# A graph-attention layer on one core: the channel Gram band in blocks of 64, and the odd keys' move first in its slot

## The chip, the cores and the metric

One NeuronCore of a Trainium2 chip runs the whole layer in one launch. The metric is the device time of one execution in microseconds; the median of the runs counts.

## The reference, cut to what matters

```python
B, C, H, W = (16, 256, 64, 32); HID = C // 8          # n = h * w = 2048 pixels
alpha = _bn_relu(einsum('bchw,oc->bohw', x, wa), ...)  # queries, HID channels
sigma = _bn_relu(einsum('bchw,oc->bohw', x, ws), ...)  # keys, HID channels
att = einsum('bkn,bkm->bnm', af, sf)
att = softmax(where(adj, att, NEG), axis=2)            # adj: the 8 neighbours of a pixel
h_s = einsum('bnm,bcm->bcn', att, xf)
Gc = einsum('bcn,bdn->bcd', xf, xf)                    # channel Gram
catt = softmax(where(cadj, Gc, NEG), axis=2)           # cadj: channels c-1 and c+1
h_p = einsum('bcd,bdn->bcn', catt, xf)
out = (1 - gama) * x + gama * elu(h_s + h_p)
```

Of the Gram matrix only the entries next to the diagonal are used. All data is fp32.

## The kernel before, in words

An image (one of 16 in the batch) is cut into four quarters of 16 rows of pixels; a quarter of an image is a step, and the main loop has one slot t per step, with q = t mod 4. Channels sit two to a partition: channel 2p + h is half h of partition p. The work of several steps overlaps in a slot, each engine having its own order, written out by hand, and semaphores between them.

TensorE (PE) in slot t first transposes the probabilities of step t-1 (line 542, tile `tr`). In even slots it makes the scores of two steps (tile `score`). Between that and the two phases of the z sums of step t-1 (`z_sums`, tile `z`, which multiplies probabilities with x by key) one job for the next image is fitted into each slot: slot 0 projects the odd keys, slot 1 the queries, slot 2 the even keys (all into the bank `gb`), and slot 3 makes the Gram band of the next image, also into `gb`. After the z sums of slot 3 a one-column matmul shifts one side of the band by a partition (`shift_gram`). All matmuls but the shift and the transposes are issued by one helper, line 467.

Every projection in `gb` has to be moved out by ScalarE (ACT) with batch norm and ReLU before the next one may write there: `move_odd` (line 268), `move_query` (263) and `move_even` (273). PE's `project_query` waits for `odd_out`, which `move_odd` raises. In slot 1 ACT's order is: two `exp_z` of step t-2 (line 307), `move_probs` of step t-1 (291), `move_odd`, two `weigh_own` (300), the four exponentials of the scores (280), `move_query`.

The Gram band sums over all pixels. Array `upper` holds x by key: 17 groups of up to 128 pixels on the partitions, 256 channels each, ordered so that columns 0 to 127 are channels 0, 2, 4, ... and columns 128 to 255 are channels 1, 3, 5, ... For one block of even channels the matmul has those columns as weights, and as moving data the odd channels beside them: as many as the block has, and one ahead. An fp32 matmul stands in the trace as two matmul records and two weight loads.

VectorE (DVE) in slot 3 takes the maxima of the scores, then waits for `gram_done` and picks the two diagonals and a copy out of the band with constant masks (`gram_pick`, lines 399 to 404), then does two `mix_channels` (382) and the normalisation of the probabilities (369, 373), for which the next slot's transposes wait. In slot 0 it makes the channel softmax from the band (408 to 420).

SyncE (SP) issues all of the large transfers in one queue: x (two images ahead), x by neighbour channel (`near`, one image ahead), x by key (`upper`, two buffers) and the stores. The second half of `upper` for image b+1 is issued in slot 1 of image b, after the first z phase of that slot, and the Gram band in slot 3 waits for it.

Of the kernel before, what the change touches and what calls it, by code (L numbers as in the profile page):

```python
# [7 lines left out]
HID = C // 8  # L8
P = 128
# [11 lines left out]
BLENDS = 4  # L21
NEG = -9000000000000000.0
TOP = 3.0e38
BAND = HID + 1
SHIFT = 64
SIDES, PAIRS, POWERS = 68, 72, 76
EVEN, ODD = 5 * KEYS, 4 * KEYS
HALVES = N // 2

# [2 lines left out]
C_BAND = 2 * P  # L32
C_END = C_BAND + 3 * BAND
C_MASK = C_END + 4
# [5 lines left out]
def graph_attention(nc, x, x_t, x_near, w_t, vectors, constants, out):  # L40
# [15 lines left out]
    with ctx:  # L56
# [12 lines left out]
        const = sb("const", [P, C_ALL])  # L69
# [12 lines left out]
        probs_t = [sb(f"probs_t{i}", [P, GQ * P]) for i in range(2)]  # L82
        band = sb("band", [P, 3, BAND])
        gram = sb("gram", [P, 1])
# [10 lines left out]
        gb = bank("gb")  # L95
# [163 lines left out]
        @block.scalar  # L259
        def _(act):  # L260
            def move_query(b):
                act.wait_ge(query_done, b + 1)
                nc.scalar.activation(query[b % 2][:, :], projections(b)[0][:, :], ACT.Relu, bias=bn[:, 7, 0:1],
                                     scale=bn[:, 6, 0:1]).then_inc(query_out, 1)

            def move_odd(b):
                act.wait_ge(odd_done, b + 1)
                nc.scalar.activation(key[b % 2][:, EVEN:EVEN + ODD], projections(b)[1][:, 0:ODD], ACT.Relu,  # L268
                                     bias=bn[:, 7, 1:2], scale=bn[:, 6, 1:2]).then_inc(odd_out, 1)

            def move_even(b):
                act.wait_ge(even_done, b + 1)
                nc.scalar.activation(key[b % 2][:, 0:EVEN], projections(b)[2][:, 0:EVEN], ACT.Relu,
                                     bias=bn[:, 7, 1:2], scale=bn[:, 6, 1:2]).then_inc(even_out, 1)

            def exp_scores(s):
                act.wait_ge(max_done, s + 1)
                for v in range(GQ):
                    at = score[s % 2][:, v * WIN:(v + 1) * WIN]
                    last = nc.scalar.activation(at, at, ACT.Exp, bias=neg_max[s % 2][:, v:v + 1], scale=-1.0, accum_out=row_sum[s % 2][:, v:v + 1])  # L280
                last.then_inc(exp_done, 1)

            def exp_gram(b):
                act.wait_ge(gram_ready, b + 1)
                nc.scalar.activation(powers, gram_d[:, :, :], ACT.Exp).then_inc(gram_exp, 1)

            def move_probs(s):
                act.wait_ge(pt_done, s + 1)
                if s >= 2:
                    act.wait_ge(z_done, s - 1)  # L290
                nc.scalar.activation(probs_t[s % 2][:, :], tr[:, :], ACT.Copy).then_inc(pt_out, 1)  # L291

            def weigh_own(s, h):
                b, q = s // QUARTERS, s % QUARTERS
                act.wait_ge(catt_done, b + 1)
                if s < 2:
                    act.wait_ge(z_open, 1)
                if s >= 2:
                    act.wait_ge(elu_done, 2 * (s - 2) + h + 1)
                nc.scalar.activation(z[s % 2][h][:, :], xs[b % XBUFS][:, 1 - h, cols(q)], ACT.Identity,  # L300
                                     scale=catt[:, h, 1 - h:2 - h], bias=1.0).then_inc(product_done, 1)

            def exp_z(s, h):
                act.wait_ge(z_done, s + 1)
                if s >= 2:
                    act.wait_ge(blend_done, s - 1)
                nc.scalar.activation(elu[s % 2][:, h, :], z[s % 2][h][:, :], ACT.Exp, bias=-1.0)\  # L307
                    .then_inc(ez_done, 1)

            act.dma_start(vec[:, :], vectors).then_inc(vec_in, 16)  # L310
            act.dma_start(wt[:, :, :], w_t).then_inc(wt_in, 16)
            act.wait_ge(bn_var, 1)
            nc.scalar.activation(bn[:, 1, :], bn[:, 0, :], ACT.Sqrt).then_inc(bn_root, 1)
            nc.scalar.activation(warm[:, :], bn[:, 0, 0:1], ACT.Exp)
            act.wait_ge(bn_done, 1)
            move_query(0)
            move_odd(0)
            move_even(0)
            for t in range(STEPS + 2):
                b, q = t // QUARTERS, t % QUARTERS  # L320
                ahead = b + 1 < B
                if q == 3 and ahead:
                    move_even(b + 1)
                for h in range(HALF):
                    if real(t - 2):
                        exp_z(t - 2, h)
                if q == 0 and b < B:
                    exp_gram(b)
                if real(t - 1):
                    move_probs(t - 1)  # L330
                if q == 1 and ahead:
                    move_odd(b + 1)
                for h in range(HALF):
                    if real(t):
                        weigh_own(t, h)
                if real(t):
                    exp_scores(t)
                if q == 1 and ahead:
                    move_query(b + 1)

        @block.vector
        def _(dve):
# [54 lines left out]
            def gram_pick(b):  # L397
                dve.wait_ge(gram_done, b + 1)
                then(nc.vector.tensor_tensor(band[:, :, :], const[:, C_BAND:C_BAND + 3 * BAND]
                                             .rearrange("p (l k) -> p l k", l=3),  # L400
                                             gb[:, 0:BAND].unsqueeze(1).to_broadcast([P, 3, BAND]),
                                             ALU.mult))
# [3 lines left out]
            def gram_softmax_in(b):  # L406
                dve.wait_ge(shift_done, b + 1)
                nc.vector.tensor_tensor(gb[:, PAIRS:PAIRS + 3], gb[:, SIDES:SIDES + 3], const[:, C_END:C_END + 3], ALU.add)
                then(nc.vector.tensor_tensor(gb[:, PAIRS + 3:PAIRS + 4], gb[:, SHIFT:SHIFT + 1],
                                             const[:, C_END + 3:C_END + 4], ALU.add))  # L410
# [54 lines left out]
        def _(pe):  # L465
            def mm(o, l, r, start, stop, **kw):
                return nc.tensor.matmul(o, l, r, start=start, stop=stop, skip_group_check=True, **kw)  # L467
# [35 lines left out]
            def gram_band(b):  # L503
                if b > 0:
                    pe.wait_ge(even_out, b + 1)
                for i in range(2):
                    pe.wait_ge(upper_in[b % 2][i], 16 * (b // 2 + 1))
                for g in range(GROUPS + 1):
                    keys = upper[b % 2][0:P if g < GROUPS else KEYS, g, :]
                    for blk in range(P // HID):  # L510
                        mine, other = blk * HID, P + blk * HID - 1
                        last = mm(gb[mine:mine + HID, 0:BAND], keys[:, mine:mine + HID], keys[:, other:other + BAND],
                                  g == 0, g == GROUPS, tile_position=(0, mine))
                last.then_inc(gram_done, 1)

            def shift_gram(b):
                pe.wait_ge(gram_side, b + 1)
                mm(gb[:, SHIFT:SHIFT + 1], const[:, C_DOWN:C_DOWN + P], gram[:, 0:1], True, True)\
                    .then_inc(shift_done, 1)
# [55 lines left out]
            for i in range(2):  # L575
                for h in range(HALF):
                    last = mm(z[i][h][:, :], zeros_b[:, 0:P], zeros_b[:, :], True, True)
# [3 lines left out]
            for t in range(STEPS + 1):  # L581
                b, q = t // QUARTERS, t % QUARTERS
                ahead = b + 1 < B
# [20 lines left out]
def shape_constants():  # L604

    import numpy as np
    const = np.zeros((P, C_ALL), np.float32)
    i = np.arange(P)
    const[i, C_ID + i] = 1.0
    const[i[1:], C_DOWN + i[:-1]] = 1.0  # L610
    const[i, C_BAND + i % HID] = 1.0
    const[0, C_BAND] = 0.0
    for n in range(1, 3):
        const[i, C_BAND + n * BAND + i % HID + 1] = 1.0
    const[0, C_END] = NEG
    const[P - 1, C_END + 3] = NEG
    kind, query_row, query_col = i // KEYS, (i // W) % 2 + 1, i % W
    key_row, key_col = np.arange(WIN) // W, np.arange(WIN) % W
    key_row = (key_row + 2 * kind[:, None]) % 4
    di = abs(query_row[:, None] - key_row)  # L620
    dj = abs(query_col[:, None] - key_col)
    near = (di <= 1) & (dj <= 1) & ~((di == 0) & (dj == 0))
    for n in range(3):
        inside = np.ones((P, WIN), bool)
        if n == 0:
            inside &= ~((kind[:, None] == 0) & (key_row == 0))
        if n == 2:
            inside &= ~((kind[:, None] == 1) & (key_row == 3))
        const[:, C_MASK + n * WIN:C_MASK + (n + 1) * WIN] = np.where(near & inside, 0.0, NEG)
    return const  # L630
# [28 lines left out]
```

## Time and profile before

| | |
|---|---|
| median of 2 runs | 479.09 us (476.71 to 481.47) |
| profiled execution | 480.42 us |
| its span, first to last instruction | 478.6 us |
| mean granted TensorE clock | 0.862 of full speed |
| busy: PE / DVE / ACT / POOL | 82% / 65% / 64% / 61% |
| instructions | 16523, of these PE 2 x 6576 |
| moved by DMA | 137.84 MB, mean 288 GB/s |

The span is what the profile's times count from; about 2 us lie around it. The granted clock is TensorE's share of its full 2.4 GHz. Busy shares are means over the whole run; the image-long stretches and the chain of waits tell more.

### The profile page before, as it was taken

How to read it: one execution, taken by the hardware profiler on the slowest of the kernel's cores; microseconds unless marked ns; L12 is line 12 of the kernel's file. 1: busy time of each engine (PE TensorE's matmuls, PEld its weight loads, DVE VectorE, ACT ScalarE, POOL GpSimd, SP SyncE). 2: the span in 40 equal slices, each digit the busy share in tenths (PEclk: the TensorE clock that was granted, in tenths of full speed). 3: DMA queues.
4: the chain of work that ended last, by engine and by line, in shares of the span. 5: the costliest groups of instructions: out<-in, count | busy, mean ns of one | idle time of the engine just before them, and what ended most of it. 6: DMA issues, size and time to landing. Idle time of an engine off the chain costs nothing.

```text
span 478.6 us, 16523 instructions
## 1 busy us (share of the span) xinstructions
PE 391.8 (82%) x6576; PEld 292.4 (61%) x6576; DVE 313.4 (65%) x1072; ACT 306.0 (64%) x900; POOL 291.5 (61%) x198
## 2 busy tenths in 40 slices
PE   4879897868988987868888888797888889788794
PEld 1438476556765756556675756566575666657683
DVE  1157865646687767574765877575678585757774
ACT  2247774836878575674756777483678767667662
POOL 2006866655777656673766777374677766657761
PEclk8759897977999889898968999796899998889757
DMA  8899988878999989896998999887799998957213
GB/s 276 344 357 307 384 286 301 280 258 268 318 368 325 313 283 380 236 330 229 312 333 244 352 339 351 273 294 268 254 333 353 337 300 279 342 159 276 79 62 134
DMA packets 40623, 137.84 MB, mean 288 GB/s; under 512 B 3297, under 2 KB 3681, under 8 KB 36449
## 3 DMA queue, kind: packets, MB, share of 16 engines
q1 hardware_dynamic: 40256, 136.71, 82.7%
q8 instruction: 52, 0.85, 0.7%
q14 instruction: 27, 0.21, 0.1%
q10 hardware_dynamic: 288, 0.07, 0.1%
HBM read 103.21 MB, written 33.55 MB: 286 GB/s over the span
## 4 chain that ended last, share of the span: by engine, by line
PE 58%; DMA 13%; issue 12%; ACT 8%; DVE 8%; SPq 0%; ACTq 0%; DVEq 0%
PE z L467 31%; PE gb L467 19%; DMA upper<-x_t_dram 11%; PE score L467 5%; PE tr L542 3%; DVE elu L388 3%; ACT elu L307 2%; ACT score L280 2%; DMA x<-x_dram 2%; ACT key L268 2%; DVE probs L373 2%; ACT probs_t L291 2%; DVE z L382 1%; ACT z L300 1%; DVE row_inv L369 0%
## 5 line engine op out<-in xcount | busy, mean ns | idle before, releaser
L467 PE MATMUL z<-probs_t,upper 64*128 64x128 f32 (+1 forms) x2304 | 195.7, 307 | 28.5 <-issue 23.7
L467 PEld LDWEIGHTS z<-probs_t,upper 64*128 64x128 f32 x2304 | 176.0, 213 | 65.0 <-issue 49.0
L242 POOL TENSOR_SCALAR elu<-elu,vec,mix 128x1024 f32<-128x1024 f32 x62 | 74.0, 1194 | 159.7 <-DVE elu L388 159.7
L246 POOL TENSOR_TENSOR blend<-elu,blend 128x1024 f32<-128x1024 f32 x62 | 146.1, 2357 | 9.5 <-POOL elu L242 0.4
L307 ACT ACTIVATE elu<-z 128x512 f32<-128x512 f32 x128 | 69.5, 595 | 115.8 <-PE z L467 115.8
L388 DVE SCALAR_TENSOR_TENSOR elu<-elu,z 128x512 f32<-128x512 f32 x124 | 79.5, 682 | 66.5 <-ACT elu L307 66.5
L467 PE MATMUL gb<-x,wt 128*32 128x256 f32 (+2 forms) x720 | 77.2, 555 | 20.6 <-ACT key L268 20.0
L280 ACT ACTIVATE score<-score,neg_max 128x128 f32<-128x128 f32 x256 | 87.0, 342 | 10.9 <-DVE neg_max L364 10.8
L300 ACT ACTIVATE z<-x,catt 128x512 f32<-128x512 f32 x128 | 83.9, 697 | 14.6 <-DVE catt L420 14.4
L382 DVE SCALAR_TENSOR_TENSOR z<-near,catt,z 128x512 f32<-128x512 f32 x128 | 90.3, 750 | 3.4 <-ACT z L300 3.4
L236 POOL TENSOR_SCALAR blend<-x,mix 128x1024 f32<-128x1024 f32 x64 | 72.0, 1126 | 7.5 <-DMA x<-x_dram 7.5
L364 DVE CUSTOM_DVE_ANT_0 score<-score,const 128x128 f32<-128x128 f32 x256 | 66.4, 321 | 5.9 <-PE score L467 5.9
L542 PE MATMUL tr<-const,probs 128*128 128x128 f32 x256 | 45.0, 302 | 9.8 <-DVE probs L373 9.0
L280 ACT ACTIVATION_READ_ACCUMULATOR score<-score,neg_max 128x1 f32 x256 | 53.0, 207 | 0.0
L467 PEld LDWEIGHTS gb<-x,wt 128*32 128x32 f32 x720 | 21.0, 121 | 47.7 <-ACT key L268 23.7
L373 DVE TENSOR_TENSOR probs<-score,row_inv 128x512 f32<-128x512 f32 x64 | 44.3, 692 | 2.4 <-DVE row_inv L369 0.3
L467 PE MATMUL score<-key,query 32*64 32x128 f32 x1024 | 43.0, 309 | 2.6 <-issue 2.6
L291 ACT ACTIVATE probs_t<-tr 128x512 f32<-128x512 f32 x64 | 38.3, 598 | 5.8 <-PE tr L542 5.4
L542 PEld LDWEIGHTS tr<-const,probs 128*128 128x128 f32 x256 | 30.2, 154 | 16.0 <-DVE probs L373 14.2
L467 PEld LDWEIGHTS score<-key,query 32*64 32x64 f32 x1024 | 33.2, 151 | 9.0 <-issue 9.0
L467 PE MATMUL gb<-upper 128*32 128x33 f32 (+1 forms) x2176 | 27.4, 204 | 12.6 <-DMA upper<-x_t_dram 7.5
L364 DVE DVE_READ_ACCUMULATOR2_ANT neg_max<- 128x1 f32 x256 | 36.1, 141 | 0.0
(49 smaller groups left out, 139.5 us busy)
## 6 DMA issues: line engine op xcount, KB each, us to landing
x<-x_dram SPq DMA_DIRECT2D x32, 1024.0 KB, 8.2
near<-x_near_dram SPq DMA_DIRECT2D x64, 512.0 KB, 6.8
out_dram<-blend SPq DMA_DIRECT2D x62, 512.0 KB, 7.2
upper<-x_t_dram SPq DMA_DIRECT2D x16, 1152.0 KB, 6.4
upper<-x_t_dram SPq DMA_DIRECT2D x16, 1024.0 KB, 7.3
out_dram<-blend SPq DMA_DIRECT2D x4, 256.0 KB, 2.0
const<-constants_dram SPq DMA_DIRECT2D x1, 243.5 KB, 12.8
const<-constants_dram SPq DMA_DIRECT2D x1, 128.0 KB, 2.2
```

The lines of the kernel that those rows point to most:

```text
L236: nc.gpsimd.tensor_scalar(blend[s % BLENDS][:, :, :], xs[b % XBUFS][:, :, cols(q)], mix[:, 0:1], 0.0 if s < TAIL else mix[:, 1:2], ALU.mul ...
L242: nc.gpsimd.tensor_scalar(elu[s % 2][:, :, :], elu[s % 2][:, :, :], vec[:, V_GAMA:V_GAMA + 1], mix[:, 1:2], ALU.mult, ALU.add).then_inc(ga ...
L246: nc.gpsimd.tensor_tensor(blend[s % BLENDS][:, :, :], elu[s % 2][:, :, :], blend[s % BLENDS][:, :, :], ALU.add).then_inc(blend_done, 1)
L280: last = nc.scalar.activation(at, at, ACT.Exp, bias=neg_max[s % 2][:, v:v + 1], scale=-1.0, accum_out=row_sum[s % 2][:, v:v + 1])
L300: nc.scalar.activation(z[s % 2][h][:, :], xs[b % XBUFS][:, 1 - h, cols(q)], ACT.Identity, scale=catt[:, h, 1 - h:2 - h], bias=1.0).then_in ...
L307: nc.scalar.activation(elu[s % 2][:, h, :], z[s % 2][h][:, :], ACT.Exp, bias=-1.0)\
L364: last = nc.vector.tensor_tensor_reduce(at, at, mask, -1.0, TOP, ALU.add, ALU.min, neg_max[s % 2][:, v:v + 1])
L373: nc.vector.tensor_tensor(probs[s % 2][:, :, :], score[s % 2][:, :].rearrange("p (v m) -> p v m", m=WIN), row_inv[s % 2][:, :].unsqueeze(2 ...
L382: nc.vector.scalar_tensor_tensor(zh[:, :], near[b % 2][:, q, h, :], catt[:, h, h:h + 1], zh[:, :], ALU.mult, ALU.add).then_inc(mix_done, 1)
L388: nc.vector.scalar_tensor_tensor(to, elu[s % 2][:, h, :], 1.0, z[s % 2][h][:, :], ALU.min, ALU.max).then_inc(elu_done, 1)
L467: return nc.tensor.matmul(o, l, r, start=start, stop=stop, skip_group_check=True, **kw)
L542: last = nc.tensor.transpose(tr[:, v * P:(v + 1) * P], probs[s % 2][:, v, :], ident)
```

## The change

The Gram band is made in two blocks of 64 channels in place of four of 32. For each of the 17 groups there are two matmuls (64 weight columns, 65 moving columns) and not four (32 and 33), the masks get 65 columns each, and the places in the bank behind the band move up by 32. Apart from that, ACT's `move_odd` stands first in slot 1 and not between `move_probs` and `weigh_own`.

```diff
-BAND = HID + 1
-SHIFT = 64
-SIDES, PAIRS, POWERS = 68, 72, 76
+BLOCK = 64
+BAND = BLOCK + 1
+SHIFT = 96
+SIDES, PAIRS, POWERS = 100, 104, 108
...
             for t in range(STEPS + 2):
                 b, q = t // QUARTERS, t % QUARTERS
                 ahead = b + 1 < B
+                if q == 1 and ahead:
+                    move_odd(b + 1)
                 if q == 3 and ahead:
                     move_even(b + 1)
...
                 if real(t - 1):
                     move_probs(t - 1)
-                if q == 1 and ahead:
-                    move_odd(b + 1)
                 for h in range(HALF):
...
-                    for blk in range(P // HID):
-                        mine, other = blk * HID, P + blk * HID - 1
-                        last = mm(gb[mine:mine + HID, 0:BAND], keys[:, mine:mine + HID], keys[:, other:other + BAND],
+                    for blk in range(P // BLOCK):
+                        mine, other = blk * BLOCK, P + blk * BLOCK - 1
+                        last = mm(gb[mine:mine + BLOCK, 0:BAND], keys[:, mine:mine + BLOCK], keys[:, other:other + BAND],
                                   g == 0, g == GROUPS, tile_position=(0, mine))
...
-    const[i, C_BAND + i % HID] = 1.0
+    const[i, C_BAND + i % BLOCK] = 1.0
     const[0, C_BAND] = 0.0
     for n in range(1, 3):
-        const[i, C_BAND + n * BAND + i % HID + 1] = 1.0
+        const[i, C_BAND + n * BAND + i % BLOCK + 1] = 1.0
```

## Rows read from the trace of the kernel before

**Rows 1.** The page's part 4: shares of the chain by engine

```profile
PE 58%; DMA 13%; issue 12%; ACT 8%; DVE 8%; SPq 0%; ACTq 0%; DVEq 0%
```

**Rows 2.** The waits of PE: total us, times, longest us

```profile
PE z L467 <- issue: 23.7, 8, 4.2
PE gb L467 <- ACT key L268: 20.0, 15, 1.5
...
PE gb L467 <- DMA upper<-x_t_dram: 7.5, 6, 2.2
PE gb L467 <- issue: 5.7, 5, 1.7
...
PE score L467 <- issue: 2.6, 2, 2.1
```

**Rows 3.** The chain in order of time, around 99 us: start, us, what

```profile
97.11 1.54 PE gb L467 x124
98.64 0.36 PE z L467 x3
99.00 4.21 issue
```

**Rows 4.** Stretches between pauses: us, busy (records) by engine, clock, DMA

```profile
75.54:103.21 27.67, 21.79 (x378) 16.02 (x378) 19.14 (x66) 18.76 (x56) 18.55 (x12) 0.83 0.89 302
...
270.50:300.78 30.28, 24.36 (x505) 18.96 (x506) 22.45 (x76) 20.45 (x65) 22.65 (x15) 1.00 1.00 346
```

**Rows 5.** The page's part 3, DMA queues: packets, MB, share

```profile
q1 hardware_dynamic: 40256, 136.71, 82.7%
q8 instruction: 52, 0.85, 0.7%
```

**Rows 6.** DMA queues in the window 100.8 to 101.8 us alone

```profile
q8 instruction: 1, 0.02, 5.5%
```

**Rows 7.** Stretches from one Gram start to the next, and all 15 summed

```profile
97.11:128.91 31.80, 25.87 (x417) 20.15 (x421) 19.21 (x67) 19.04 (x57) 18.59 (x13) 0.79 0.82 268
...
155.40:181.34 25.94, 23.56 (x418) 17.18 (x421) 17.15 (x59) 16.88 (x53) 17.10 (x12) 0.87 0.88 307
...
353.81:380.61 26.80, 21.06 (x411) 15.95 (x412) 21.49 (x76) 20.98 (x60) 20.11 (x14) 1.00 0.99 351
380.61:407.08 26.47, 23.61 (x411) 17.18 (x412) 17.63 (x59) 17.34 (x54) 17.58 (x12) 0.87 0.89 301
...
sum 418.16, PE 349.92 PEld 260.97 DVE 282.31 ACT 278.49 POOL 264.44; mean PE 23.33 PEld 17.40 DVE 18.82 ACT 18.57 POOL 17.63
```

**Rows 8.** Timeline, start of a slot 1: start, us, engine, what [idle before]

```profile
167.18 0.66 PE L542 MATMUL tr<-const,probs 128*128 128x128 f32 x4 [1.03 <-DVE probs L373]
167.88 0.60 ACT L291 ACTIVATE probs_t<-tr 128x512 f32<-128x512 f32 x1 [0.60 <-PE tr L542]
...
168.37 0.56 ACT L268 ACTIVATE key<-gb,bn 128x256 f32<-128x256 f32 x1
168.98 3.56 PE L467 MATMUL gb<-x,wt 128*32 128x512 f32 x16 [1.14 <-ACT key L268]
```

**Rows 9.** Timeline: a Gram band, scores, a query projection, two z phases

```profile
155.40 2.25 PE L467 MATMUL gb<-upper 128*32 128x33 f32 x136 [2.17 <-DMA upper<-x_t_dram]
...
161.54 1.10 PE L467 MATMUL score<-key,query 32*64 32x128 f32 x32
...
228.83 1.92 PE L467 MATMUL gb<-x,wt 128*32 128x512 f32 x16 [1.14 <-ACT key L268]
...
230.69 2.71 PE L467 MATMUL z<-probs_t,upper 64*128 64x64 f32 x36
```

**Rows 10.** Tile gb by line: min/median/max ns, first and last start

```profile
L399 DVE TENSOR_TENSOR band<-const,gb x16: 250/256/259, 18.6 to 437.4; 128x99 f32<-128x99 f32 x16
...
L412 DVE TENSOR_TENSOR gram_d<-gb,pair_max x16: 160/161/161, 20.3 to 442.1; 128x4 f32<-128x4 f32 x16
```

**Rows 11.** The chain in order of time, a pause after the last Gram start

```profile
437.19 1.60 issue
```

## The prediction

> **What bounds the kernel now.** I read the chain of waits first. Of the span 58% is TensorE (PE) work, 13% is transfers, and 12% is "issue", time in which the engine waited for nothing that the profile shows [rows 1]. So PE sets the pace, and what matters is why it stops. The list of PE's waits answers [rows 2]: 23.7 + 5.7 + 2.6 = 32.0 us behind no releaser at all, in 15 pauses, and 20.0 us behind the odd keys' move on ACT, 15 times. Only 7.5 us are waits for x by key.
>
> The second view, the chain in order of time, shows where one pause stands [rows 3]: 124 records of the Gram band and three of the z sums pass in 1.54 + 0.36 = 1.9 us, and then PE stands still for 4.21 us with its semaphores satisfied. The third view counts PE's matmul and weight-load records from the end of one pause to the end of a later one [rows 4]: 378 + 378 = 756 in one stretch, 505 + 506 = 1011 in another. These are 3 and 4 times 252.5. The page has a DMA queue of kind "instruction" with 52 packets and 0.85 MB [rows 5]; PE's 2 x 6576 records over 52 packets are 253 a packet, one packet per pause distance. In the pause at 99.00 one such packet moves between 100.8 and 101.8 us [rows 6], and PE goes on at 103.21. My reading: **PE drains its instruction stream faster than the stream is refilled**, and the Gram band, 272 instructions in some 1.7 us (136 x 1.54/124), is where it can. From the start of that block to its release 1.9 + 4.21 = 6.1 us passed; I take 6.1 us as the refill's time beside this traffic. A block of 253 that lasts longer does not pause.
>
> At this point the Trainium skill speaks otherwise. Its page "Runtime: NRT & Kernel Launch", section "Instruction fetch mechanics", says that the stream comes in 16 KiB blocks of 256 instructions, ahead of execution, and that crossing a block costs "one DMA tail-bump, mostly hidden". The packets and their spacing agree with its block; whether it is hidden is the third rival below.
>
> The fourth view cuts the run into images, from one Gram start to the next [rows 7]. Fifteen images take 418.16 us, 27.88 each. They differ much: the image with the 4.21 us pause takes 31.80 us with its DMA engines 0.82 busy; two images without any pause take 25.94 and 26.47 us at a share of 0.88 and 0.89; one whose transfers fill the engines (0.99) runs at 351 GB/s and takes 26.80 us. So transfers come close behind PE. The data queue moves 136.71 MB [rows 5], 8.54 MB an image; at 351 GB/s that is 24.3 us, the floor under any gain. The page "DMA: Bandwidth & Descriptors" of the Trainium skill, section "Specifications", puts a core's HBM limit at about 358 GB/s, which by itself would be an estimate of 23.9 us; the trace's best stretch comes close to it.
>
> **The change, part by part.**
>
> *Instruction count.* An image's Gram band goes from 17 x 4 matmuls to 17 x 2. Each fp32 matmul is two records with two weight loads, so 272 instructions become 136. The densest block of 253 is then: Gram 136, both z phases 72, the shift 4, transposes 8, half of the scores 33. With the Gram at 2.2 us (below), z at 2.7 [rows 9], transposes at 0.66 [rows 8] and half of the scores at 0.55 [rows 9] it lasts 6.1 us and the shift, as long as the refill's 6.1. Hence the pauses should shrink to a few tenths or vanish. What is late next is the path of the two images without a pause, 26.2 us on average.
>
> *Gram time on PE.* Each of the column groups still passes 34 records, each now 65 columns and not 33, in two groups side by side instead of four. Full-clock prices: the query's 512 columns, four groups side by side, 16 records in 1.92 us [rows 9], are 0.94 ns a column; the scores, 32 records of 128 columns in halves of 64, 1.10 us [rows 9], are 1.07 ns if four run at once. 34 x 65 x 0.94 to 1.07 = 2.08 to 2.37 us; I take 2.2, against 1.7 now, so +0.5. Bounds: if only the count of instructions matters, 68 records at 12.4 ns are 0.84 us, a gain of 0.85; if the two groups do not overlap, 4.2 to 4.7 us, a loss of 2.5 to 3.0. At the lower granted clock (the query took 3.56 us there [rows 8], 1.74 ns a column) it is 3.8 us, against 2.25 [rows 9]. PE goes on directly from the Gram to the z sums, and on DVE the pick, both channel mixes and the normalisation queue behind it, so a longer Gram has no cover.
>
> *Gram pick on DVE.* The multiply and the reduction go from 99 to 195 elements. The 99-element multiply takes 256 ns, the 4-element subtraction 161 [rows 10]: 1.0 ns an element, +0.1 us. The reduction is taken alike. Bounds: nothing, or both in proportion to size, +0.5. I count all of the +0.2, since the next transposes wait for DVE's normalisation behind it. A bigger constant table (96 more columns) and the other places in the bank cost nothing: the table loads once, beside the first x.
>
> *Odd keys first.* In slot 1 ACT now does exp_z twice, moves the probabilities and then the odd keys, and PE's query projection waits: transposes end at 167.84, ACT moves the probabilities from 167.88, the odd keys from 168.37, and the query starts at 168.98 after 1.14 us of idling [rows 8]. With the odd keys first the projection can follow the transposes at once: 1.14 us an image here, 20.0/15 = 1.33 by the wait list. What the 0.56 us move delays: both exp_z, then the probabilities' move. That one has idled 0.60 us for the transposes [rows 8], which takes it in; without that cover it costs 0.56 us. The new wait at the head (the odd projection) cannot hold exp_z for long, since PE makes that projection ahead of the z phase for which exp_z waits anyway. No DMA is issued from ACT here, and no other queue is passed. SP's load of x by key hangs on the z phase after the query, so it too is issued 1.14 us earlier.
>
> *Sum for an image:* 26.2 - 1.14 + 0.5 + 0.2 = 25.76 us, above the transfers' 24.3. Fifteen images: 15 x (27.88 - 25.76) = 31.8 us. One of the pauses, 1.60 us, lies after the last Gram start [rows 11] and goes too. The profiled execution took 480.4 us: 480.4 - 33.4 = 447.0. The median of the two runs is 1.3 us under the profiled one, so 445.7, say 446.
>
> **The rivals.** *(a) Full transfers:* with the waits gone PE also stays at the higher clock (those two images ran at 0.87 of it), and the transfers alone bound. At the 346 GB/s of a stretch at a share of 1.00 [rows 4] an image takes 24.7 us: 15 x 3.2 + 1.6 = 49 us, 430. For it: such stretches occur. Against: each load of x by key goes out only after a z phase, which leaves gaps.
>
> *(b) Transfers give it back:* the by-key load, issued two slots ahead, lands later the fuller the engines, and PE waits for it instead. At the fullest image's 26.8 us: 15 x 1.08 + 1.6 = 18 us, 461. For it: the 7.5 us of such waits now. Against: that image was carrying 9.4 MB (26.80 x 351), more than its own 8.54, catching up after a pause.
>
> *(c) The change misses the pauses:* they hang on something other than the count of instructions, or the refill gets slower. Then 15 x (1.14 - 0.7) = 7 us remain: 472. Against: the spacing [rows 4] and the packet inside a pause [rows 6]. By the Trainium skill's "Runtime: NRT & Kernel Launch", section "Instruction fetch mechanics", it would go this way, since a hidden refill leaves the pauses another cause.
>
> *(d) Slower:* the 64-wide halves run one after the other and the Gram lands at the low clock: 68 x 65 x 1.74 = 7.7 us, 5.4 more than 2.25, on PE's and DVE's path alike. An image takes 26.2 - 1.14 + 5.4 + 0.2 = 30.7 us: +42 us, 521. It decides from a Gram that is 3.3 us longer (27.88 + 0.64 - 25.26). Against: the scores' halves of 64 do 32 records in 1.10 us, 34 ns each for 128 columns, which without overlap would be 0.27 ns a column.
>
> **How the numbers follow.** Forecast 0.60, (a) 0.12, (b) 0.15, (c) 0.08, (d) 0.05. The likeliest case gives 446 us. With (a) and (b) and the Gram's bounds inside, the range is 429 to 463, and (c), (d) and some edges of the rest lie outside. About 2%, 9.6 us, is what a measurement of this kernel can tell from no change. Under 469.5: the forecast, (a), (b) and a little of (c), 0.88; within 2% most of (c), 0.07; slower (d), 0.05.
>
> **What would show it.** Right: PE's list has under 8 us behind "issue"; the instruction queue has about 43 packets (10976 records / 253); no wait for ACT's key ahead of the query; the Gram's 68 records in 2.1 to 2.4 us at full clock; images of 25 to 26.5 us with a DMA share of 0.92 or more. Wrong: pauses of several us that still stand a whole number of 253 records apart; waits for x by key of 2 us in most images (b); a Gram over 4 us (d). If the time is off with all of these as told, the size of the image's path at mixed clocks is the weak term.

## The result and the profile after

| | before | after |
|---|---|---|
| median | 480.31 us (10 runs) | 416.7 us (413.27 to 425.05, 11 runs) |
| ratio, 95% interval | | 0.8668 [0.8629, 0.8707] |
| span of the profiled execution | 478.6 us | 413.7 us |
| mean granted TensorE clock | 0.862 | 0.968 |

The changed kernel is 63.6 us faster. 446 us was forecast, with 429 as the low end of the range: the direction was right, and the gain is nearly twice the 34 us that were forecast. Some executions of every kernel run at a lower clock and take longer, so a ratio here and below compares the undisturbed ones, and where a kernel left too few of these for an interval its median stands.

The waits of PE in the changed kernel (total us, times, longest us) stand against [rows 2]:

```profile
PE tr L543 <- DVE probs L374: 17.2, 32, 1.6
PE gb L468 <- DMA upper<-x_t_dram: 15.5, 15, 1.7
PE z L468 <- DMA x<-x_dram: 4.6, 1, 4.6
PE z L468 <- ACT probs_t L292: 2.4, 3, 1.1
```

The 32.0 us behind "issue" are gone altogether, and so are the 20.0 us behind ACT's key. What is left in the loop is waits of at most 1.7 us, among them one for x by key in nearly every image. The instruction queue of the page's part 3 [rows 5] has become

```profile
q8 instruction: 43, 0.70, 0.6%
```

as many packets as 10976 records make at 253 each. The stretches from one Gram start to the next (us, then busy time and records of PE, PEld, DVE, ACT and POOL, granted clock, DMA share, GB/s) stand against [rows 7]:

```profile
110.98:135.40 24.42, 21.60 (x342) 16.61 (x343) 20.05 (x72) 19.56 (x58) 18.88 (x13) 1.00 1.01 361
135.40:159.51 24.11, 21.60 (x343) 16.63 (x343) 19.05 (x65) 18.57 (x56) 18.27 (x12) 1.00 1.00 352
159.51:183.06 23.55, 21.60 (x343) 16.61 (x343) 18.82 (x66) 18.33 (x57) 18.59 (x12) 1.00 1.00 355
183.06:206.87 23.81, 21.60 (x342) 16.61 (x343) 19.64 (x67) 19.15 (x58) 18.59 (x12) 1.00 1.00 365
```

Read three columns together. The clock is at its higher level, 2.4 GHz, throughout these images. PE is busy 21.60 us in each of them; the two images of [rows 7] without a pause had 23.56 and 23.61, with a Gram that was shorter. And the transfers run at 352 to 365 GB/s. All 15 images take 22.9 to 24.4 us, 23.7 in the mean. Over the run PE's time falls in two parts of similar size: busy 391.8 to 361.2 us, idle within the span 86.8 to 52.5.

Slot 1 in the timeline (start, us, engine, what, idle before), against [rows 8]:

```profile
122.42 0.66 PE L543 MATMUL tr<-const,probs 128*128 128x128 f32 x4 [0.69 <-DVE probs L374]
123.01 1.92 PE L468 MATMUL gb<-x,wt 128*32 128x512 f32 x16
123.11 0.60 ACT L292 ACTIVATE probs_t<-tr 128x512 f32<-128x512 f32 x1 [0.26 <-PE tr L543]
```

The query projection follows the transposes without a gap, and ACT moves the probabilities beside it. In the chain of waits the transfers now have the largest share, where PE had it in [rows 1]:

```profile
DMA 33%; PE 29%; DVE 22%; ACT 9%; issue 7%; SPq 0%; DVEq 0%
```

The "issue" that is left in it is made of steps of at most 0.6 us, none of them a wait of PE. In order of time, an image's path with the Gram and the load in it reads

```profile
101.19 1.27 PE z L468 x18
102.47 8.37 DMA upper<-x_t_dram
...
110.98 2.37 PE gb L468 x68
113.38 0.37 DVE band L400
113.77 0.38 DVE gb L404
```

The Gram's 68 records take 2.37 us, and each image's chain runs over the flight of one load, 8.37 us from the first z phase of slot 1 to the Gram. Whether the rate of the transfers or that flight sets the pace is asked below. The pick on DVE, with [rows 10] as its counterpart:

```profile
L400 DVE TENSOR_TENSOR band<-const,gb x16: 356/357/359, 19.2 to 375.1; 128x195 f32<-128x195 f32 x16
L404 DVE TENSOR_REDUCE gb<-band x16: 364/365/366, 19.6 to 375.5; 128x3 f32<-128x195 f32 x16
```

### The profile page after: what moved, and what is told of

The parts are those of the page before. It is cut to its first block, busy times and chain, and to the rows that moved or that the text cites. A ratio compares the mean times of both kernels' runs of the same rounds, so it can differ in the third digit from the quotient of the medians.

```text
span 413.7 us, 14347 instructions
## 1 busy us (share of the span) xinstructions
PE 361.2 (87%) x5488; PEld 274.4 (66%) x5488; DVE 315.3 (76%) x1072; ACT 305.7 (74%) x900; POOL 291.1 (70%) x198
## 3 DMA queue, kind: packets, MB, share of 16 engines
q1 hardware_dynamic: 40256, 136.76, 91.8%
## 4 chain that ended last, share of the span: by engine, by line
DMA 33%; PE 29%; DVE 22%; ACT 9%; issue 7%; SPq 0%; DVEq 0%
DMA upper<-x_t_dram 30%; PE gb L468 16%; PE z L468 9%; ACT score L281 6%; DVE probs L374 5%; DVE elu L389 5%; PE tr L543 3%; DVE z L383 3%; ACT z L301 3%; DMA x<-x_dram 2%; DVE gb L404 1%; DVE band L400 1%; DVE row_inv L370 1%; DVE pair_inv L420 1%; DVE catt L421 1%
## 5 line engine op out<-in xcount | busy, mean ns | idle before, releaser
L468 PEld LDWEIGHTS z<-probs_t,upper 64*128 64x128 f32 x2304 | 155.7, 191 | 44.8 <-issue 29.2
L468 PE MATMUL z<-probs_t,upper 64*128 64x128 f32 (+1 forms) x2304 | 173.6, 285 | 5.2 <-ACT probs_t L292 2.4
L468 PE MATMUL gb<-x,wt 128*32 128x256 f32 (+2 forms) x720 | 65.2, 480 | 2.0 <-DMA x<-x_dram 2.0
L543 PE MATMUL tr<-const,probs 128*128 128x128 f32 x256 | 43.4, 293 | 17.7 <-DVE probs L374 17.2
L281 ACT ACTIVATION_READ_ACCUMULATOR score<-score,neg_max 128x1 f32 x256 | 51.8, 202 | 0.0
L468 PE MATMUL gb<-upper 128*64 128x65 f32 (+1 forms) x1088 | 37.6, 224 | 15.5 <-DMA upper<-x_t_dram 15.5
L468 PEld LDWEIGHTS gb<-upper 128*64 128x64 f32 (+1 forms) x1088 | 34.7, 137 | 20.2 <-issue 19.1
L543 PEld LDWEIGHTS tr<-const,probs 128*128 128x128 f32 x256 | 27.7, 144 | 24.9 <-DVE probs L374 23.7
L468 PE MATMUL score<-key,query 32*64 32x128 f32 x1024 | 36.4, 279 | 0.0
L468 PEld LDWEIGHTS gb<-x,wt 128*32 128x32 f32 x720 | 19.0, 110 | 23.3 <-issue 14.6
```

Source lines behind the costliest of these rows:

```text
L543: last = nc.tensor.transpose(tr[:, v * P:(v + 1) * P], probs[s % 2][:, v, :], ident)
```

## The experiments

Theories: PE's pauses come from the density of its instruction stream (refill), and transfers bound what is left; rivals stand in each expectation. Twelve kernels were run, each against the kernel before on its chip (medians of before: 477.20, 477.42 and 478.93 us).

**The parts alone.** Wide Gram blocks with the old order on ACT:

```diff
-                if q == 1 and ahead:
-                    move_odd(b + 1)
                 if q == 3 and ahead:
...
                     move_probs(t - 1)
+                if q == 1 and ahead:
+                    move_odd(b + 1)
```

> The wide Gram blocks alone, the odd keys' move in its old place. Refill theory (PE's pauses come from the density of its instruction stream, and transfers at some 357 GB/s bound what is left): no pauses behind no releaser, about 15 x 1.1 us of waits for ACT's key come back, but most of them stand in for the 15.5 us that the changed kernel waits for x by key; 417 to 426 us. Rival (both parts add up on PE's path): 416.7 + 17 to 20 = 434 to 437 us.

Measured: 0.9197 [0.9050, 0.9343], median 439.52 us. Its profile (of an execution of 446.71 us) has no pause, and 17.1 us of waits for the keys, which did not stand in for the waits for x by key (15.4 us):

```profile
PE gb L468 <- ACT key L269: 17.1, 15, 1.1
PE gb L468 <- DMA upper<-x_t_dram: 15.4, 11, 1.9
```

The rival came nearer: the parts add up, which speaks against full transfers as the bound. The same profile has images at both levels of the clock, with the same instructions and no pause in any; three of them:

```profile
66.20:91.30 25.10, 21.67 (x342) 16.60 (x342) 19.66 (x68) 19.27 (x58) 18.67 (x13) 1.00 1.00 341
197.00:224.20 27.20, 23.23 (x342) 18.13 (x343) 19.55 (x69) 19.05 (x57) 18.66 (x13) 0.94 0.96 320
224.20:251.50 27.30, 23.23 (x344) 18.14 (x345) 19.63 (x69) 19.16 (x57) 18.73 (x13) 0.94 0.94 315
```

Of the thirteen images from 41.6 us on, six are wholly at the higher level and take 25.2 us in the mean; in seven the clock falls to its lower level for a while (0.93 or 0.94 in the mean of the image), and they take 26.7, with 1.6 us more of PE's busy time. A fall costs some 1.5 us. And a DMA share of 1.00 goes with 341 GB/s here and with 365 above: the share does not tell that a rate is the highest.

The odd keys first, alone (the diff's ACT part on the kernel before):

> The old Gram of 32-wide blocks, only ACT's odd keys first. Refill theory: a pause ends when the refill lands, so part of what PE saves ahead of it is spent in a longer pause; pauses stay at 30 us or more in total, 466 to 476 us. Rival (parts add up): 480 - 17 to 20 = 460 to 463 us, pauses unchanged at 32 us.

Measured: 0.9630 [0.9504, 0.9755], median 456.76 us, less than either expected. Pauses of 26.9 us remain (21.7 + 3.8 + 1.4), some 5 us fewer; the saving ahead of a pause is not given back in it, but part of it in the waits for x by key, which rise from 7.5 to 14.0 us. The two parts' ratios multiply to 0.886; together they give 0.867.

**Count against width.** The changed kernel with two matmuls for each block's moving columns:

```diff
-                        last = mm(gb[mine:mine + BLOCK, 0:BAND], keys[:, mine:mine + BLOCK], keys[:, other:other + BAND],
-                                  g == 0, g == GROUPS, tile_position=(0, mine))
+                        for lo, hi in ((0, 33), (33, BAND)):
+                            last = mm(gb[mine:mine + BLOCK, lo:hi], keys[:, mine:mine + BLOCK], keys[:, other + lo:other + hi],
+                                      g == 0, g == GROUPS, tile_position=(0, mine))
```

> The changed kernel with each Gram matmul's 65 moving columns in two matmuls of 33 and 32: as many instructions as before the change (272 an image), but 64-wide blocks and the same columns in all. Refill theory: a block of 253 passes in about 2.5 us again, pauses of 2 to 4 us come back in most images, 25 us or more in total, 450 to 475 us. Rival (the width of the blocks, or the time of the Gram, made the gain): no pauses, 415 to 430 us.

Measured: median 458.13 us (448.01 to 458.74). This kernel keeps the amount of the Gram's work and not its values. The time is as the refill theory had it, for another reason. Its pauses are only 1.9 us in total, but its Gram takes

```profile
123.22 4.29 PE L468 MATMUL gb<-upper 128*64 128x33 f32 x136 [0.94 <-DMA upper<-x_t_dram]
```

4.29 us for 136 records, 31.5 ns each, where 68 records of 65 columns took 2.37, 35 ns each. Half as many columns cost nearly the same. The 272 instructions, spread over 4.3 us and not 1.7, hardly pause: density, not count alone. The Gram's extra 1.92 us, 31 us for 16 of them, is the least that the time rose by (448.01 - 416.7 = 31.3), as it should be if a longer Gram has no cover.

Half the Gram at the old width:

```diff
-                for g in range(GROUPS + 1):
+                for g in range(0, GROUPS + 1, 2):
```

> The kernel before with every second group of the Gram left out (9 of 17, so the sum is over half of the pixels): 32-wide blocks, 144 instructions, about 0.9 us. Refill theory: the densest 253 records last about 5 us, so pauses of at most 1 us are left, under 8 us in total; 420 to 432 us, the waits for ACT's key stay. Rival (width made the gain): pauses near 25 us or more, 460 us or more.

Measured: median 437.86 us (428.02 to 442.91). Pauses are 1.0 us in total, with 32-wide blocks:

```profile
PE gb L467 <- ACT key L268: 18.0, 15, 1.5
...
PE z L467 <- issue: 0.5, 2, 0.4
PE score L467 <- issue: 0.5, 1, 0.5
```

Width is not needed for the pauses to go; fewer instructions in the burst suffice. That is the refill theory's side of the argument, here with a Gram of 0.95 us, so the Gram's own duration does not do it either. The median lies above the 420 to 432 us expected. In the profile (428.02 us) the mean clock is 0.917 although the pauses are gone, and neighbouring images show it:

```profile
88.19:112.13 23.94, 20.27 (x347) 15.27 (x347) 19.62 (x68) 19.53 (x58) 18.62 (x12) 1.00 1.01 359
112.13:140.06 27.93, 26.20 (x346) 20.24 (x346) 18.06 (x64) 17.70 (x55) 17.82 (x12) 0.76 0.91 297
```

The second holds no pause; a wait of 1.26 us for x by key stands right ahead of it. So pauses are not all that lets the clock fall.

**Is it the refill's traffic?** The kernel before without most neighbour loads:

```diff
                 if b >= 2:
-                    sp.wait_ge(mix_done, 2 * ((b - 2) * QUARTERS + q) + 2)
+                    return
...
-                dve.wait_ge(near_in[b % 2][q], 16 * (b // 2 + 1))
+                dve.wait_ge(near_in[b % 2][q], 16)
```

> The kernel before with x by neighbour channel loaded for the first two images alone (the others mix in old data). Theory that the refill of PE's instructions stands behind data in the DMA engines: with 2.1 MB an image less it comes sooner, pauses fall from 32 us to under 22 us, 455 to 470 us. Rival (the refill's time is its own): pauses of 28 us or more, 472 us or more.

Measured: 0.9869 [0.9801, 0.9937], median 474.78 us, pauses 23.8 + 6.0 + 3.0 = 32.8 us. The rival was right: a quarter less traffic does not shorten the pauses, so the amount of data beside the refill is not what makes it some 6 us long.

**What bounds the changed kernel?** The same edit on the changed kernel:

> The changed kernel with x by neighbour channel loaded for the first two images alone (the others mix in old data): 2.1 MB an image less to read, everything on the engines alike. Theory that transfers bound the changed kernel (8.54 MB an image at 352 to 365 GB/s are its 23.7 us): the waits for x by key vanish, images fall to PE's and the softmax's path of about 22.3 us, 390 to 400 us. Rival (the path with its waits for probabilities bounds, transfers only come close): 410 us or more.

Measured: 0.8787 [0.8678, 0.8896], median 414.8 us: nothing gained against 416.7. Its images take 22.7 to 25.6 us, 23.7 in the mean as before the edit, at far fewer bytes, and the by-key load of 1152 KB takes as long to land, 8.5 us (8.4 before the edit). A long and a short image:

```profile
163.90:188.00 24.10, 21.58 (x344) 16.60 (x344) 19.36 (x69) 18.86 (x57) 18.56 (x13) 1.00 0.88 270
234.00:256.70 22.70, 21.52 (x342) 16.62 (x342) 19.20 (x66) 18.66 (x57) 18.36 (x13) 1.00 0.89 288
```

One such flight took 8.62 us while 271 GB/s moved; one in the changed kernel 9.05 us at 355 GB/s. So the rate over an image does not bound. The other edit leaves the bytes and moves one load:

```diff
+                if q == 1 and b + 1 < B:
+                    load_by_key(b + 1, 1)
                 if b + 1 < B:
                     load_near(b + 1, q)
...
-                if q == 1 and b + 1 < B:
-                    load_by_key(b + 1, 1)
```

> The changed kernel with the second half of x by key issued at the head of slot 1, ahead of the neighbour load, some 3 us earlier. Theory of full transfers: the same bytes at the same rate, other loads come later for it; 411 to 418 us. Rival (the loop from the z phase through this one load to the Gram bounds, not the rate): PE's 15.5 us of waits for x by key vanish, 400 to 404 us.

Measured: 0.8503 [0.8433, 0.8574], median 400.41 us (397.59 to 401.21), the fastest kernel of this study, faster than both:

```profile
131.00:153.60 22.60, 21.47 (x342) 16.54 (x342) 19.03 (x66) 18.49 (x57) 18.19 (x13) 1.00 1.01 382
153.60:176.30 22.70, 21.57 (x345) 16.60 (x344) 19.37 (x66) 18.92 (x58) 18.61 (x13) 1.00 1.02 379
176.30:199.00 22.70, 21.56 (x345) 16.61 (x344) 19.37 (x66) 18.92 (x57) 18.60 (x13) 1.00 1.00 378
...
PE gb L468 <- DMA upper<-x_t_dram: 0.7, 2, 0.4
```

The same bytes pass at 378 to 382 GB/s, and the waits for x by key fall from 15.5 to 0.7 us. The load's own flight is no shorter, 9.2 us; it starts earlier. What bounded the changed kernel was the flight of one load that was issued late. Now PE is busy 21.5 of 22.7 us.

With the old order on ACT in that kernel:

> Wide Gram blocks, the odd keys' move in its old place, and the early load. If PE's own path bounds with the load out of the way: the wait for the odd keys adds 15 x 1.1 us to the 400 us of the changed kernel with the early load, 415 to 420 us. If the rate of the transfers had bounded at 337 to 365 GB/s: 430 us or more, as without the early load.

Measured: 0.8777 [0.8728, 0.8826], median 420.69 us, in line with PE's path; images of 23.9 us against 22.7, so the wait for the odd keys is worth 1.2 us an image. The early load on the kernel before:

> The kernel before with the second half of x by key issued at the head of slot 1. Theory that the loop from the z phase through this load to the next Gram bounds only where PE has no pauses: the 7.5 us of waits for x by key vanish, pauses and waits for the odd keys stay, 466 to 478 us. Rival (the loop bounds the kernel before too): 450 to 460 us.

Measured: 0.9501 [0.9425, 0.9577], median 460.18 us; pauses 29.4 us in total. It gave 19 us, near the rival, where my theory had the 7.5 us of waits vanish. The waits for x by key did vanish and the pauses shrank by 2.6 us, but PE's busy time also fell, from 391.8 to 383.3 us at the same work: part of the gain is clock. This run has images with the old Gram, without a pause and at the higher level of the clock throughout:

```profile
257.10:280.60 23.50, 20.88 (x411) 15.90 (x410) 19.18 (x66) 19.07 (x58) 18.61 (x13) 1.00 1.00 368
```

A try at a better version copies the neighbour channels inside SBUF from x, in four copies a slot in place of one load:

> The changed kernel with x by neighbour channel copied inside SBUF from x, which is there already, in place of the load from HBM; four copies a slot. If HBM's rate is the limit: HBM moves 6.4 MB an image and not 8.5, images near 22.5 us, 392 to 402 us. If the DMA engines are the limit (as many bytes as before pass them, in as many pieces): no gain, 415 to 440 us.

Measured: median 474.45 us. Waits for x by key are 51.4 us. The copies take the DMA engines' time all the same (a share of 89.8% against 91.8%), and the load that PE waits for lands in 10.2 us. SyncE's own instructions also come to 15% of the chain of waits, 0% in the changed kernel, so how much is the copies' transfer and how much their issuing was not taken apart.

**What does standing still cost?** Useless matmuls in the wait for the odd keys:

```diff
                 if b > 0:
+                    for _ in range(FILL):
+                        mm(score[0][:, :], zeros_b[:, 0:P], zeros_b[:, :], True, True)
                     pe.wait_ge(odd_out, b + 1)
```

> The wide Gram blocks with the odd keys' move in its old place, and four bf16 matmuls of 512 columns of zeros into a free bank in the wait for it (0.9 us at full clock), so that PE does not stand idle there; they make nothing. Theory that an idle PE pays twice, by the wait and by the lower clock after it: the clock rises from about 0.95 to 0.965 or more, and the time falls under the kernel without filling (434 to 440 us), to 420 to 430 us. Rival (the time lost is the wait alone): the same time or, for the matmuls' tails, 1 to 4 us more.

Measured: 0.9288 [0.9200, 0.9376], median 437.86 us, against 439.52 without filling. The listed wait fell from 17.1 to 3.9 us; the mean clock was 0.949 to 0.966 in its four runs, 0.933 to 0.964 without filling. No gain clear of that spread: my theory failed here. The matmuls put no earlier end to what PE waits for, and the time stayed that of the kernel with the wait.

A longer standstill, made by ACT (`held_done` orders the copies):

```diff
                 if q == 1 and ahead:
+                    if b % 4 == 2:
+                        for _ in range(8):
+                            held[0] += 1
+                            nc.scalar.activation(scratch[:, :], zeros_b[:, :], ACT.Copy).then_inc(held_done, 1)
+                            act.wait_ge(held_done, held[0])
                     move_odd(b + 1)
```

> The changed kernel with eight useless ACT copies of 512 elements ahead of the odd keys' move in 4 of the 15 slots 1, so that PE stands still for about 4 us there, as in a pause. Theory that a standstill also lowers the clock after it: 4 x (4 + 3) = 28 us, 440 to 450 us, and the mean granted clock falls from 0.968 to 0.94 or less. Rival (the wait alone): 4 x 4 = 16 us or less, 425 to 434 us, the clock at 0.96.

Measured: 0.9079 [0.9045, 0.9113], median 435.24 us, between the two; the mean clock fell to 0.946.

```profile
PE gb L477 <- ACT key L271: 16.4, 4, 4.2
PE gb L477 <- DMA upper<-x_t_dram: 11.3, 11, 2.7
...
163.60:192.10 28.50, 23.17 (x342) 16.79 (x342) 18.07 (x64) 22.55 (x63) 17.80 (x12) 0.94 0.84 294
192.10:215.40 23.30, 21.69 (x345) 16.66 (x345) 19.92 (x67) 19.55 (x59) 19.23 (x13) 1.00 1.01 370
```

PE stood still for 16.4 us in four places and was busy 370.1 us, 8.9 more than without, at the same work. The image of 28.50 us shows the price of one standstill: 23.17 us busy against 21.60, some 1.6 us for the lower clock behind it. (The last of the four images also has a fall behind a wait of 2.7 us for x by key, so 8.9 / 4 = 2.2 us is too high.) The waits for x by key took 4.2 us of the sum back, and the median rose by 18.5 us for 16.4 us of standing still. A standstill of 4.1 us is dearer than its length, by some 1.6 us where nothing takes it back.

## Why the prediction was wrong

*The pauses* went as forecast: 32.0 us to none, 43 packets. That they come from a burst of instructions is shown by the half Gram (32-wide, 1.0 us of pauses) and the split one (272 instructions over 4.3 us, 1.9 us). That they end with a refill, the trace of the kernel before bears out further than [rows 6]: in 12 of its 15 pauses a packet of the instruction queue starts 2.2 to 2.6 us before PE goes on. The 6.1 us came from one pause; from 253 records ahead of a pause to its end the 15 pauses have 3.5 to 7.1 us, ten of them 5.3 to 6.5. That the traffic beside the refill sets its time, as I put it, is not borne out. By the Trainium skill's page "Runtime: NRT & Kernel Launch", section "Instruction fetch mechanics", crossing a block is mostly hidden. The 32.0 us [rows 2] are what was not hidden here, and the measurement decides.

*The Gram* took 2.37 us and not 2.2: +0.7 where +0.5 was forecast. *The pick* took 357 + 365 ns for what was 256 + 265: +0.2 as forecast. *The odd keys* are worth 1.2 us an image, forecast 1.14.

*The step that failed* is the base of "26.2 - 1.14 + 0.5 + 0.2 = 25.76": an image takes 23.7 us, and 15 x 2.0 = 30 us is the whole miss. The 26.2 came from two images of before without a pause of their own [rows 7], but they ran at a clock of 0.87: 23.6 us busy for work that takes 21.6 - 0.7 = 20.9 at full clock, 2.7 us. The early load on the kernel before shows the same work at full clock, 20.88 us busy in an image of 23.50; with 23.5 in place of 26.2 the sum would have been 23.3. I saw the 0.87 and left full clock to rival (a). Nor were pauses what lowered the clock in those two images. In the first it is at its lower level in two stretches:

```profile
155.26:158.68 3.42, 3.28 (x146) 3.18 (x148) 1.13 (x6) 1.59 (x9) 3.27 (x3) 0.50 1.04 414
168.92:172.33 3.41, 3.35 (x16) 0.59 (x16) 2.54 (x8) 2.63 (x11) 3.26 (x3) 0.50 1.00 389
```

The first stretch begins with the Gram, behind the 2.17 us wait for x by key [rows 9], the second with the query projection, behind 1.03 us for the probabilities and 1.14 us for the odd keys [rows 8]. In the changed kernel the key wait is gone, the waits for x by key are 1.7 us at most, and the clock stays up in the table of stretches; with wide blocks and the key wait still there it fell in seven images of thirteen; with the early load in that kernel too, and so without waits for x by key, in none of the fourteen behind the first. So removing the pauses was not enough by itself to keep the clock up. The runs point to the key wait and the wait for x by key together, but which waits let it fall was not settled. How the some 41 us by which PE's other work ran shorter over the run (its busy time fell by 30.6 while the Gram's rose by 10.2) divide among pauses and waits of each kind was not settled either.

*The floor* failed too. "At 351 GB/s that is 24.3 us, the floor under any gain": the changed kernel's images take 23.7 in the mean, and with the early load 22.7 at 378 to 382 GB/s. I had taken the highest rate seen for the highest there is, because the DMA share stood at 0.99. The page "DMA: Bandwidth & Descriptors" of the Trainium skill, section "Specifications", has about 358 GB/s for a core. The stretches with the early load lie above it. Rival (a) came nearest, at 430 us, with the clock right and this floor wrong. What bounded was neither rate nor PE alone but the flight of the by-key load, which rival (b) named as the danger.

## What to carry to other kernels

Before a path is taken as the base of a sum, price its work at the clock it will have once the change is made: an image free of the wait that the change removes may still pay for other waits, also for one that stands just ahead of it. A DMA share near 1.00 is no proof of a bound by rate; take bytes away, or issue the awaited load earlier, and see which moves the time. And where PE stops without a releaser, count instructions between the stops: a short burst of small matmuls can outrun its instruction stream, and fewer, larger ones can be faster although they take PE longer.

## What the runs showed of the hardware

A 64-wide fp32 Gram record costs 31.5 ns with 32 or 33 moving columns and 35 ns with 65, against 12.4 ns for a 32-wide one with 33 (1.54 us for 124 records, [rows 3]). Stretches at a DMA share of 1.00 moved from 341 to 382 GB/s. A load of 1152 KB landed in 8.4 us beside 8.5 MB an image and in 8.5 us beside a quarter less. In 12 of 15 pauses PE went on 2.2 to 2.6 us after the start of a packet of its instruction queue.
